# Local attention and feed-forward layers: other stages, other PSUM turns, a shift by transposition and a transposed feed-forward

### Which function is being tuned?

```
x = x + global_attention(layernorm(x))        # x is (1, 2048, 128)
y = layernorm(x)
for i in range(6):                            # DEPTH
    y = attn_layer(shift_tokens(y), Wqkv[i], q_scale[i], k_scale[i], Wo[i]) + y
    y = ffn_layer(shift_tokens(y), ln_g[i], ln_b[i], W1[i], b1[i], W2[i], b2[i]) + y
x = x + y

shift_tokens(t): a, s = split(t, 2, -1); s moves one token later; concatenate([a, s], -1)
attn_layer: q, k, v = split(x @ Wqkv)         # 16 heads of 64
    q = rotary(l2norm(q) * qs); k = rotary(l2norm(k) * ksc)
    softmax(8 q k^T + mask) v                 # windows of 32, looking at their own and the one before
    return out @ Wo                           # (2048, 1024) @ (1024, 128)
ffn_layer: xn = layernorm(x) * g + bln; a, gate = split(xn @ W1 + b1)      # 2 x 341
    return a * gelu(gate) @ W2 + b2
```

### Which lines change?

The body of the local layers is written anew.

- A unit goes through seven stages (lags 0 to 6 in the loop over steps), where it went through four.
- Three pairs of PSUM banks rotate over ten uses in each step (RING). `free` waits for the reader of the use three turns earlier. Two single banks, psA and psB, serve the small products.
- Ahead of the projections no DMA shifts the tokens: the unshifted block is transposed, and ACT writes the upper 64 features one column later. The shift ahead of the feed-forward stays a DMA, now into two buffers.
- The feed-forward's first product comes out transposed (features by tokens, in six pieces with W1 stationary). ACT applies the GELU with the bias as a column, and DVE forms gT in three pieces. The transpositions of gs, the copies to gT and the addition of b1 are gone.
- q1/q2 and k1/k2 replace t1/t2, pr has two buffers, and the flag of the first block is a constant of the program.
- The loads of the next layer's weights move from steps 3 to 5 to steps 7 to 9 of a layer; b1 is loaded as columns.
- The residual x1 is added unit by unit in the last layer, and the output is stored unit by unit.
- In the global part, the events "max1" and "guard" come one step earlier, and `take` stands ahead of `a_max`.

```diff
-                ev[8], ev[10], ev[12] = "max0", "max1", "guard"
+                ev[8], ev[9], ev[11] = "max0", "max1", "guard"
...
+        RING = (("S", 2), ("Q", 0), ("kT", 1), ("K", 0), ("V", 0), ("qT", 1), ("pT", 2), ("oT", 3), ("h", 5), ("O", 2))
+        STEPS = range(-1, NT + 6)
+        turns = [(kind, s - lag) for s in STEPS for kind, lag in RING if 0 <= s - lag < NT]
+        slot = {t: i % 3 for i, t in enumerate(turns)}
+        earlier = {t: turns[i - 3] for i, t in enumerate(turns) if i >= 3}
+        read_by = {"S": "sub_done", "Q": "sqq_done", "kT": "kT_ready", "K": "sqk_done", "V": "v_ready", "qT": "qT_ready",
+                   "pT": "pT_ready", "oT": "oT_ready", "h": "g_done", "O": "o_ready"}
...
             @block.tensor
+                def free(kind, n):
+                    if (kind, n) in earlier:
+                        before, unit = earlier[kind, n]
+                        pe.wait_ge(m[read_by[before]], unit + 1)
...
+                def turn(kind, n, src, done):
+                    o = flat[slot[kind, n]]
+                    for i in range(PAIRS):
+                        last = pe.transpose(o[:, P * i:P * (i + 1)], src[:, P * i:P * (i + 1)], ident[:])
+                    last.then_inc(m[done], 1)
+                for s in STEPS:
...
+                        free("S", n)
...
+                        project(n, 0, "Q", "q_done")
...
+                        turn("kT", n, kn, "kT_done")
...
+                        project(n, 1, "K", "k_done")
...
+                            last = pe.matmul(psA[:, 0:D], otT[:, i, :], wo[:, n // NB % 2, D * i:D * (i + 1)],
...
+                        pe.transpose(psB[:, 0:P], xn[:], ident[:]).then_inc(m["xnT_done"], 1)
...
+                        project(n, 2, "V", "v_done")
...
+                        turn("qT", n, q1[:, n % 2, :], "qT_done")
...
+                        pe.transpose(psA[:, 0:P], xa[:, n % NB, :], ident[:]).then_inc(m["xT_done"], 1)
...
+                            last = pe.matmul(psB[:, 0:D], gT[0:r, i, :], w2[0:r, n // NB % 2, D * i:D * (i + 1)],
...
+                        turn("pT", n, pr[:, n % 2].rearrange("p a b c -> p (a b c)"), "pT_done")
...
+                        turn("oT", n, ot, "oT_done")
...
+                        for a in range(2):
+                            for i, (lo, r) in enumerate(FC):
+                                last = pe.matmul(R[slot["h", n]][0:r, a, P * i:P * (i + 1)],
+                                                 w1[:, n // NB % 2, FF * a + lo:FF * a + lo + r], xnT[:], start=True, stop=True)
+                        last.then_inc(m["h_done"], 1)
...
             @block.scalar
+                        for i, (lo, r) in enumerate(FC):
+                            last = act.activation(gl[0:r, i, :], R[slot["h", n]][0:r, 1, P * i:P * (i + 1)], ACT.Gelu,
+                                                  bias=b1_cols[0:r, n // NB % 2, 3 + i:4 + i])
...
+                        act.activation(xsT[low, n % 3, :], psA[low, 0:P], ACT.Copy)
+                        act.activation(xsT[high, n % 3, 1:P], psA[high, 0:P - 1], ACT.Copy)
+                        carry = zeros[high, :] if n % NB == NB - 1 else psA[high, P - 1:P]
+                        act.activation(xsT[high, (n + 1) % 3, 0:1], carry, ACT.Copy).then_inc(m["xT_ready"], 1)
...
             @block.vector
+                        for i, (lo, r) in enumerate(FC):
+                            last = dve.scalar_tensor_tensor(gT[0:r, i, :], R[slot["h", n]][0:r, 0, P * i:P * (i + 1)],
+                                                            b1_cols[0:r, n // NB % 2, i:i + 1], gl[0:r, i, :], ALU.add, ALU.mult)
+                        last.then_inc(m["g_done"], 1)
```

More of the change, by code:

```diff
@@ L705, in body @@
                     ul, jb = divmod(st, NB)
-                    if jb == 13 and not (last and ul == 3):
-                        guards(events_before(it, ul, 12, first, last) + 1, (ul + 1) % 4)
+                    if jb == 12 and not (last and ul == 3):
+                        guards(events_before(it, ul, 11, first, last) + 1, (ul + 1) % 4)
                     if opens and o == 0:
@@ L920, in body @@
                         dve.tensor_copy(outT[:].rearrange("p a b -> p (a b)"), psO[:, 0:2 * P]).then_inc(o_read, 1)
+                    if jb > 0:
+                        take(unit_events(ul, first, last), jb - 1, it, ul, first, last)
                     if not (last and st + LEAD >= 4 * NB):
@@ L1235, in wp @@
[L1235 to L1253, removed]
+                dve.tensor_tensor(xa[:], xa[:], rs16[:].unsqueeze(2).broadcast_to([P, NB, D]), ALU.mult)
@@ L1255, in local_layers, with has @@
+        LAST = NT - NB
+        def has(n):
+            return 0 <= n < NT
         with nc.Block() as block:
@@ new lines, in _ @@
+                    if has(n):
+                        pe.wait_ge(m["xT_ready"], n + 1)
+                        if n % NB == 0:
+                            pe.wait_ge(m["w_dma"], (n // NB + 1) * (16 * NWL))
+                        free("Q", n)
+                        project(n, 0, "Q", "q_done")
+                    n = s - 1
+                    if has(n):
+                        pe.wait_ge(m["kn_done"], n + 1)
+                        free("kT", n)
+                        turn("kT", n, kn, "kT_done")
@@ new lines, in _ @@
+                    n = s
+                    if has(n):
+                        free("K", n)
+                        project(n, 1, "K", "k_done")
+                    n = s - 4
+                    if has(n):
+                        pe.wait_ge(m["oT_ready"], n + 1)
+                        pe.wait_ge(m["xT_ready"], min(n + 5, NT))
+                        for i in range(PAIRS):
+                            last = pe.matmul(psA[:, 0:D], otT[:, i, :], wo[:, n // NB % 2, D * i:D * (i + 1)],
+                                             start=(i == 0), stop=(i == PAIRS - 1))
+                        last.then_inc(m["wo_done"], 1)
@@ new lines, in _ @@
+                    n = s - 5
+                    if has(n):
+                        pe.wait_ge(m["xn_done"], n + 1)
+                        if n > 1:
+                            pe.wait_ge(m["x3_done"], n - 1)
+                        pe.transpose(psB[:, 0:P], xn[:], ident[:]).then_inc(m["xnT_done"], 1)
+                    n = s
+                    if has(n):
+                        free("V", n)
+                        project(n, 2, "V", "v_done")
+                    n = s - 1
+                    if has(n):
+                        pe.wait_ge(m["q_added"], n + 1)
+                        free("qT", n)
+                        turn("qT", n, q1[:, n % 2, :], "qT_done")
@@ new lines, in _ @@
+                    n = s + 1
+                    if has(n):
+                        if n >= NB:
+                            pe.wait_ge(m["x3_done"], n - NB + 1)
+                        if n > 4:
+                            pe.wait_ge(m["x2_done"], n - 4)
+                        pe.transpose(psA[:, 0:P], xa[:, n % NB, :], ident[:]).then_inc(m["xT_done"], 1)
+                    n = s - 6
+                    if has(n):
+                        pe.wait_ge(m["g_done"], n + 1)
+                        pe.wait_ge(m["xnT_ready"], min(n + 2, NT))
@@ L1392, in step @@
+                    n = s - 2
+                    if has(n):
+                        par = n % 2
+                        pe.wait_ge(m["pT_ready"], n + 1)
+                        pe.wait_ge(v2_dma[par], (n // 2 + 1) * 160)
+                        free("O", n)
+                        o = flat[slot["O", n]]
                         for i in range(PAIRS):
-                            last = pe.matmul(flat[3][:, 0:D], otT[:, i, :], w[:, D * i:D * (i + 1)],
-                                             start=(i == 0), stop=(i == PAIRS - 1))
@@ L1395, in step @@
-                        last.then_inc(m["wo_done"], 1)
-                steps(pe, step)
+                            for w in range(NW):
+                                last = pe.matmul(o[WIN * w:WIN * (w + 1), P * i:P * (i + 1)], prT[:, i, WIN * w:WIN * (w + 1)],
+                                                 v2[:, par, w, :, i, :], start=True, stop=True, skip_group_check=True)
+                        last.then_inc(m["pv2_done"], 1)
             @block.scalar
@@ L1435, in step @@
+                for s in STEPS:
+                    n = s - 1
+                    if has(n):
+                        par = n % 2
+                        act.wait_ge(m["kT_done"], n + 1)
+                        if n > 0:
+                            act.wait_ge(m["s_done"], n)
+                        keys = flat[slot["kT", n]].rearrange("p (a b) -> p a b", b=P)
                         for hp in range(2):
                             r = slice(LD * hp, LD * (hp + 1))
-                            act.activation(kT[r, 1 - par, :, hp, WIN:WIN + P], keys[r], ACT.Copy)
@@ new lines, in _ @@
+                    if has(n):
```

(214 more changed lines are left out.)

519 lines of the change are left out of this document (123 added, 396 removed).

### What did one profiled run look like?

One profiled execution on the slowest core, in us unless ns is written; L12 is line 12 of the kernel. 1 busy time (PEld: TensorE's weight loads), 2 busy tenths in 40 slices (PEclk: granted clock), 3 DMA queues, 4 the chain that ended last, 5 costly groups with the idle time before them and its releaser, 6 DMA issues. The chain is left out here.

```text
span 3661.9 us, 121537 instructions
## 1 busy us (share of the span) xinstructions
PE 3133.4 (86%) x52983; PEld 2292.0 (63%) x52983; DVE 2503.8 (68%) x3404; ACT 2070.3 (57%) x2481; POOL 2294.0 (63%) x1606
## 2 busy tenths in 40 slices
PE   3499999999999999488888888888888888888885
PEld 2377777777777777256666666666666666666664
DVE  5777777777777774366676666766676667666673
ACT  2255555555555554256666666666666666666663
POOL 1545545454554540577777777777777777777772
PEclk7699999999999999699999999999999999999997
DMA  4645454544445450422223222322222232222221
GB/s 110 104 80 88 80 86 78 87 80 86 84 83 85 81 87 5 133 59 57 53 54 90 61 54 65 77 57 61 75 66 54 61 81 63 54 57 60 54 53 38
DMA packets 277481, 260.20 MB, mean 71 GB/s; under 512 B 106263, under 2 KB 220840, under 8 KB 276824
## 3 DMA queue, kind: packets, MB, share of 16 engines
q1 hardware_dynamic: 275272, 252.05, 32.4%
q10 hardware_dynamic: 1680, 0.40, 0.1%
HBM read 98.30 MB, written 40.37 MB: 38 GB/s over the span
## 5 line engine op out<-in xcount | busy, mean ns | idle before, releaser
L660 ACT ACTIVATE prob<-psS 128x1024 f32<-128x1024 f32 x512 | 524.2, 1024 | 603.0 <-PE psS L537 599.9
L824 DVE TENSOR_TENSOR colmax<-psS,colmax 128x1024 f32<-128x1024 f32 x480 | 587.2, 1223 | 315.3 <-PE psS L537 313.5
L537 PE MATMUL psS<-diag,pst 128*128 128x64 bf16 x16384 | 587.3, 195 | 13.9 <-issue 13.7
L537 PEld LDWEIGHTS psS<-diag,pst 128*128 128x128 f16 x16384 | 520.9, 99 | 74.1 <-issue 20.5
L1266 PE MATMUL R<-wqkv,xsT 128*128 128x512 f32 x1152 | 557.4, 607 | 1.5 <-ACT qT L1402 1.1
L529 PE MATMUL psS<-qst,kst 48*128 48x128 bf16 (+1 forms) x8192 | 382.8, 221 | 143.3 <-DMA pst<-p_parts 85.7
L758 POOL TENSOR_TENSOR rel<-rel,rec 128x1024 f32<-128x1024 f32 x64 | 151.8, 2372 | 510.5 <-DVE rec L837 510.5
L1530 POOL TENSOR_TENSOR pr<-pr,rnq 128x1024 f32<-128x1024 f32 x96 | 182.7, 1903 | 394.7 <-DVE pr L1611 394.7
L529 PEld LDWEIGHTS psS<-qst,kst 48*128 48x128 bf16 (+1 forms) x8192 | 235.6, 95 | 301.5 <-issue 156.6
L571 PE MATMUL psO<-prob,v 128*9 128x128 f32 x8192 | 326.3, 276 | 6.0 <-issue 5.4
L1266 PEld LDWEIGHTS R<-wqkv,xsT 128*128 128x128 f32 x1152 | 198.7, 192 | 164.1 <-issue 162.5
(11 more groups left out here) (190 smaller groups left out, 6341.9 us busy)
## 6 DMA issues: line engine op xcount, KB each, us to landing
v<-vs SPq DMA_DIRECT2D x576, 128.0 KB, 2.4
pst<-p_parts SPq DMA_DIRECT2D x512, 128.0 KB, 4.9
p_parts<-stage SPq DMA_DIRECT2D x64, 512.0 KB, 3.0
v<-vs SPq DMA_DIRECT2D x384, 64.0 KB, 2.0
wqkv<-in_L_ffn_Wqkv SPq DMA_DIRECT2D x18, 512.0 KB
q_stack<-qpart SPq DMA_DIRECT2D x6, 512.0 KB
qst<-q_stack SPq DMA_DIRECT2D x32, 96.0 KB, 5.2
wo<-in_L_ffn_Wo SPq DMA_DIRECT2D x6, 512.0 KB
```

Source lines behind the costliest of these rows:

```text
L537: last = pe.matmul(o, pst[:, par, g, P * jb:P * (jb + 1)], diag[:, par, g, h0:h0 + HH // 2, :], start=False, stop=(g == NG - 1), skip_grou ...
L660: act.activation(prob[:, st % 2, :], psS[:, slot_of("b", st)].rearrange("p a b -> p (a b)"), ACT.Exp)\
L824: dve.tensor_tensor(dst, src, dst, ALU.max).then_inc(a_read, 1)
```

### How fast was the old version?

| | |
|---|---|
| time, median of 3 | 3665.57 us (3654.13 to 3666.7) |
| time of the profiled execution | 3663.69 us |
| its span | 3661.9 us |
| mean granted clock of TensorE | 0.951 |
| PE busy | 3133.4 us, 86% of the span |
| PEld busy | 2292.0 us, 63% |
| DVE busy | 2503.8 us, 68% |
| POOL busy | 2294.0 us, 63% |
| ACT busy | 2070.3 us, 57% |

### What was predicted before the run?

It took TensorE to bound the local layers' loop. Start at 1505 us, 95 steps of 19.5 us (1852), less some 15 for thin first steps, plus some 80 for the drain gave about 3422; predicted 3425 us, range 3335 to 3525.

### What happened to the run time?

Faster: a run takes 8.8% less time than it did.

The changed kernel takes 3335.73 us (median of 4 runs, 3329.83 to 3357.8) where the kernel before takes 3659.85 us (now the median of 4 runs): a ratio of 0.9125, 95% interval 0.9078 to 0.9173, or 324 us less.

A forecast was written before the change was run, and what follows sets the result against it.

The forecast's parts named there:

- What bounds the layers: Local layers: TensorE bounds the loop, busy about 18.8 us of a 21.6 us step before the change.
- The work taken from TensorE: Local layers: transpositions of gs go, 0.5 us each; W1's product should take 1.5 us where it took 1.85.
- TensorE's time a step: Local layers: work left on TensorE after the change, about 18.0 us a step.
- The new waits: Local layers: three rotating bank pairs and the POOL and DVE chains with little slack, put at 1.5 us a step.
- the thin first ones: Local layers: the first steps carry less work, some 15 us off the 1852 us of 95 steps.
- The reordering in the global part: Global part, ahead of the local layers: counted as nothing.
- The drain: End of the kernel: six more stages and the last store, some 80 us where 107 us stood.
- the steps: Local layers: 95 steps of 19.5 us make 1852 us, less some 15 us for the thin first steps.
- their start: Beginning of the local layers' steps: at 1505 us, as before.
- The strongest way to slower: Local layers: bank turns and POOL's chain in one serial loop, 24 us a step, about 3850 us; slower overall had 0.04.

### Why was the prediction right in direction and too high in size?

**The main cause.** The kernel got faster because the longer pipeline puts other products between each result and the product that needs it, so TensorE stopped waiting. Its idle time fell from 2.78 to 0.26 us a step, about 239 of the 371 us that 95 steps of the local layers got shorter; the other 132 us are busy time. Two runs bear this out. With one of those waits put back (the transposition of xn right ahead of the product that needs it, and VectorE's scaling of the result later in its order) the kernel took 188 us more than without it. With the moved work alone, that is the shift by transposition and the transposed feed-forward inside the old four stages, it took 3759.22 us, 2.5% more than before. So the work that was moved away brought nothing in the old order. The longer pipeline came together with the three rotating bank pairs and a new order of all engines; no run tells these apart, and none has the longer pipeline without the moved work.

**What bounds the layers.** The prediction said TensorE, and it holds after the change too: it is busy 98.5% of the time. A run with six more transpositions on TensorE in every step, 0.55 us of busy time, took 0.56 us a step longer, 57.5 us in all.

**The work taken from TensorE.** The prediction took off 0.5 us a step for the transpositions of gs, which are gone, and 0.3 us for W1's product, which fell from 1.85 us a step (177.6 us in all) to 1.55 (149.1). Both sizes came out, but the second is not less work. In the kernel before, behind the same gap, W1's product took 1.42 us in a step with the full clock and 2.53 us in one with the half clock (start, length; then windows with length, PE busy, granted clock, DMA share, GB/s):

```profile
2427.79 1.42 PE L1333 MATMUL R<-w,xnT 128*128 128x341 f32 x4 [1.12 <-DVE xnT L1595]
2513.97 2.53 PE L1333 MATMUL R<-w,xnT 128*128 128x341 f32 x4 [1.12 <-DVE xnT L1595]
...
2428.00:2429.00 1.00, 1.00 (x4) 1.00 0.65 189
2515.00:2516.00 1.00, 1.00 (x3) 0.50 0.66 164
```

The new form streams 12 times 128 columns where the old had 4 times 341, and its 1.55 us at full clock are more than 1.42. So the 0.3 us are clock.

**TensorE's time a step was predicted at 18.0 us and came out at 17.4.** The missing step is the clock. The prediction took the old busy time as work, but part of it was the same instructions at 1.2 GHz: the granted clock was 0.97 in the mean and is 1.00 now. By an estimate, 0.03 of a step of 21.57 us, the half clock had cost about 0.6 us a step, most of it in W1's product and behind it: the transpositions of q, which come next, took 119.6 us in all before and 99.5 after, with as many instructions. I read this gain from the rows; no run isolates it. Of the 1.4 us by which TensorE's busy time fell in a step, the transpositions of gs and the clock, less the longer product, account for about 1.0; the other 0.4 stay open. The Trainium skill, "TensorE: Matmul & The Clock Gate", Part 1, describes a half and a full state of the clock, set by how busy the engine has recently been; the windows agree, with 0.50 and 1.00 wherever the clock held still. A gap need not cost clock, though: the two steps above have the same one, and with the one wait put back into the changed kernel TensorE stood idle 1.6 us in each step, and the clock stayed at 0.99 to 1.00.

**The new waits were predicted at 1.5 us a step and measured 0.26.** This is the largest error: 1.24 us in 95 steps is 118 us. The three rotating bank pairs looked like tight ties, but each reader is done just in time; the one wait that shows in the steady loop is 0.27 us a step, V's projection waiting for the square of Q. Together with TensorE's shorter time, 95 steps less the thin first ones came to 1677.8 us where the prediction had 1837.

**The reordering in the global part was counted as nothing and cost about 72 us.** With this part put back the kernel took 3263.48 us. Between 200 and 1300 us TensorE's waits for the column maximum ahead of the score products rose from 13.5 to 72.2 us, while 24.8 us of waits for the guard's transfer went away. The waits are about half of the cost: in these 1,100 us TensorE is idle 106 us where it was 69 with the part put back, and its granted clock is 0.96 where it was 0.99, by an estimate another 33 us (0.03 of 1,100). Either edit alone costs as much as both. With only the two events one step earlier (3334.41 us) TensorE waits 57.3 us in that stretch for VectorE's maximum and guard; with only `take` ahead of `a_max` (3346.47 us) VectorE waits 29.3 us for transpositions that `take` reads, and TensorE 64.9 us for the column maximum that comes behind. I read it as VectorE, in program order, being late at one place or the other.

**The drain** was predicted at 80 us and measured 77.9, where 107.2 stood.

The errors had opposite signs: 159 us too much for the steps against 70 us too little for their start. The time of 3335.73 us lies at the lower edge of the range of 3335 to 3525 us because two of them partly cancelled, not because each term was good. That it lies inside, by 0.7 us, is luck: with the global part left alone the kernel took 3263.48 us, below the range. The strongest way to slower, bank turns and GpSimd's chain in one serial loop of 24 us a step, did not come about: GpSimd is busy 187 us in 200, and still work added to TensorE shows in full.

### What carries over to other kernels?

When the limiting engine idles 13% in many small data waits, look first at how many products stand between a result and its reader, not at the work: here more units in flight, in a new order, hid the waits, and moving work in the old order only put other waits in their place. Count an engine's busy time at the clock it was granted, group by group: W1's product looked like 0.3 us of work saved and was clock. And measure small reorderings in another part of the program by themselves: here they lost 72 us behind a gain of 402.

### What did the hardware show that I had not expected?

On ScalarE, the table loads for the exponential and the GELU take 1283 ns each, two in every step, and the next ACTIVATE begins right behind, as in this step of the changed kernel (start, length):

```profile
2507.93 1.28 ACT L1415 ACT_TABLE_LOAD   x1
2509.22 0.87 ACT L1415 ACTIVATE gl<-R,b_cols 128x128 f32<-128x128 f32 x3
```

The Trainium skill, "ScalarE: Activation LUTs", What ACT_TABLE_LOAD costs, adds a drain of about 1380 ns to each switch. The load agrees to the nanosecond, but no such idle time stands before or behind it here (1.6 us ahead of all 93 loads of the GELU's table together), so the measurement decides.

On GpSimd, the power of 16 numbers a partition (the inverse roots of the norms) took 2.93 us, more than a whole 1,024-column multiplication at 1.90 us. Twice a step that is 5.9 of its 16.5 us.
